# A quantised MLP and a recurrence re-staged on one core: integers two groups ahead, a third PSUM bank, the addition moved to VectorE, a second buffer of mixed inputs

**Profiler page.** The page is one execution under the profiler, slowest core; times in us unless marked ns, Lnnn a source line. Parts: engine busy times, 40 slices in busy tenths (PEclk is TensorE's granted clock), DMA queues, the critical chain, the costliest instruction groups (busy, mean ns, idle before and its releaser), DMA issues. The chain is left out here.

```text
span 2031.1 us, 36723 instructions
## 1 busy us (share of the span) xinstructions
PE 1770.7 (87%) x11506; PEld 1314.9 (65%) x11506; DVE 1348.2 (66%) x4581; ACT 1218.6 (60%) x3343; POOL 488.7 (24%) x718
## 2 busy tenths in 40 slices
PE   6999999999999999699999899999966548885665
PEld 4788888888888888456665577776642236663343
DVE  5666666666666666334231688888858867986996
ACT  3555555555555555322222798998966626763997
POOL 6222222222222221210000343333310052222222
PEclk9999999999999999889999999999989879997897
DMA  8100000000000000140000000000000000000000
GB/s 203 25 1 1 0 0 0 0 0 1 0 1 0 1 0 1 35 185 0 1 1 0 1 1 0 0 0 0 0 1 1 1 0 1 0 1 0 22 32 31
DMA packets 17211, 27.93 MB, mean 14 GB/s; under 512 B 3024, under 2 KB 13904, under 8 KB 16720
## 3 DMA queue, kind: packets, MB, share of 16 engines
q1 hardware_dynamic: 15568, 22.53, 3.2%
q0 software_dynamic: 1536, 4.20, 1.4%
HBM read 22.52 MB, written 4.19 MB: 13 GB/s over the span
## 5 line engine op out<-in xcount | busy, mean ns | idle before, releaser
L505 ACT ACTIVATE t_pr<-t_sm,t_nmx 128x256 f32<-128x256 f32 x512 | 253.2, 496 | 88.9 <-DVE t_nmx L366 88.9
L366 DVE CUSTOM_DVE_ANT_0 t_sm<-t_ring,t_mask 128x256 f32<-128x256 f32 x512 | 181.5, 420 | 149.9 <-issue 99.8
L258 PE MATMUL t_ring<-t_xT,t_wqk 128*128 128x256 f32 x1024 | 234.1, 382 | 0.7 <-ACT t_xT L522 0.7
L258 PEld LDWEIGHTS t_ring<-t_xT,t_wqk 128*128 128x128 f32 x1024 | 191.4, 192 | 25.0 <-ACT t_xT L522 1.1
L514 ACT ACTIVATE t_at<-t_ring,t_bv 128x256 f32<-128x256 f32 x128 | 53.7, 471 | 255.0 <-PE t_ring L303 255.0
L899 ACT ACTIVATE m_hid<-m_psH,m_bias 128x512 f32<-128x512 f32 x64 | 44.0, 687 | 176.5 <-PE m_psH L821 176.5
L383 DVE TENSOR_SCALAR t_pr<-t_pr,t_rsu 128x256 f32<-128x256 f32 x512 | 146.7, 350 | 4.6
L1579 ACT ACTIVATE r_pr<-r_sm,r_nmx 128x256 f32<-128x256 f32 x256 | 130.4, 509 | 14.3 <-DVE r_nmx L1453 14.3
L821 PE MATMUL m_psH<-m_xT,m_w 128*128 128x512 f32 x256 | 123.6, 607 | 8.0 <-ACT m_xT L891 8.0
L528 ACT ACTIVATE t_pT<-t_ring 128x512 f32<-128x512 f32 x256 | 129.3, 581 | 0.0
L278 PE MATMUL t_ring<-t_qk 64*128 64x256 f32 x1024 | 128.1, 389 | 0.8 <-DVE t_qk L375 0.8
(11 more groups left out here) (286 smaller groups left out, 4041.8 us busy)
## 6 DMA issues: line engine op xcount, KB each, us to landing
out_dram<-b_res SPq DMA_DIRECT2D x16, 256.0 KB, 2.1
m_w<-in_mlp_W_dram SPq DMA_DIRECT2D x2, 1024.0 KB, 6.1
m_braw<-in_ter_w_dram SPq DMA_DIRECT2D x2, 1024.0 KB, 14.2
t_tokb<-in_tok_x_dram SPq DMA_DIRECT2D x1, 1920.0 KB, 13.7
t_wqk<-in_tok_Wq_dram SPq DMA_DIRECT2D x4, 256.0 KB, 4.4
t_wqk<-in_tok_Wk_dram SPq DMA_DIRECT2D x4, 256.0 KB, 5.3
t_wv<-in_tok_Wv_dram SPq DMA_DIRECT2D x4, 256.0 KB, 6.0
t_wo<-in_tok_Wo_dram SPq DMA_DIRECT2D x1, 1024.0 KB, 8.1
```

Of the source, the lines that this page charges most:

```text
L258: m = pe.matmul(out[:, j * T:(j + 1) * T], wqk[:, u, j, k, i * P:(i + 1) * P], xT[:, k, :], start=(k == 0), stop=(k == KB - 1))
L366: m = dve.tensor_tensor_reduce(sm[:, i, j, :], ps_in[:, t * T:(t + 1) * T], mask[:, par, t, :], -1.0, UNSET, ALU.add, ALU.min, nmx[:, i, j ...
L505: m = nc.scalar.activation(pr[:, par, i, j, :], sm[:, i, j, :], ACT.Exp, bias=nmx[:, i, j:j + 1], scale=-1.0, accum_out=su[:, i, j:j + 1])
```

**Starting point.**

| engine | busy us | share of the span |
|---|---|---|
| TensorE (PE) | 1770.7 | 87% |
| VectorE (DVE) | 1348.2 | 66% |
| ScalarE (ACT) | 1218.6 | 60% |
| GpSimd (POOL) | 488.7 | 24% |

**Reference program.**

```python
h = h + _L0_ffn_ref(_layernorm(h), ...)    # quantised MLP
h = h + _L1_attn_ref(_layernorm(h), ...)   # recurrence
h = h + _L1_ffn_ref(_layernorm(h), ...)    # ternary MLP

def _act_fake_quant(x, clip_factor):
    scale = jax.nn.sigmoid(clip_factor) * jnp.max(jnp.abs(x)) / QMAX
    return jnp.clip(_ste_round(x / scale), -QMAX - 1.0, QMAX) * scale

# quantised MLP (I = 704)
xq = _act_fake_quant(x, clip_x[0])
gate = jnp.einsum('bsh,ih->bsi', xq, _weight_fake_quant(w_gate))
up = jnp.einsum('bsh,ih->bsi', xq, _weight_fake_quant(w_up))
h = _act_fake_quant(jax.nn.silu(gate) * up, clip_down[0])
return jnp.einsum('bsi,hi->bsh', h, _weight_fake_quant(w_down))

# recurrence
xk = x * time_mix_k + xx * (1 - time_mix_k)     # xx: x shifted by one token; xv, xr alike
k, v, r = proj(xk, Wk), proj(xv, Wv), proj(xr, Wr)
kv = k * v
state = kv_t + decay * state;  o = r_t * (time_first * kv_t + state)
out = (out - mu) / jnp.sqrt(var + LN_EPS) * ln_g + ln_b
return jnp.einsum('btc,dc->btd', out, Wo)

# ternary MLP: bitlinear, gelu, bitlinear
xn = x * jax.lax.rsqrt(mean(x ** 2) + 1e-06)
scale = 127.0 / jnp.clip(jnp.max(jnp.abs(xn), axis=-1, keepdims=True), EPS, None)
```

**Change tried.** In the quantised MLP, the integers of a group are made two groups ahead, in two buffers, with the row scaling spread one tile at a time between the SiLU blocks; gate and up have three PSUM banks each instead of two. The addition into H moves from GpSimd to VectorE, group 0 of the second pass goes tile by tile, and for groups 3, 5 and 7 VectorE clamps in one instruction and ScalarE subtracts the rounding constant. In the recurrence the mixed inputs have two buffers, VectorE's order in a turn changes, and residual and maximum come one batch later. The inverse roots for the ternary MLP are taken on GpSimd batch by batch, and a GELU on one column stands at the start of that block on ScalarE. The diff, cut (declarations and bookkeeping left out):

```diff
         xr = sb("xr", [P, GT, D], BF16)
-        xi = sb("xi", [P, GT, D], BF16)
+        xi = sb("xi", [P, 2, GT, D], BF16)
         xT = sb("xT", [P, 2, KB, W], BF16)
         sil = sb("sil", [P, 2, W], F32)
...
             psX = pw("psX", [P, KB, W], BF16)
-            psG = pw("psG", [P, 2, W], F32)
-            psU = pw("psU", [P, 2, W], F32)
+            psG = pw("psG", [P, 3, W], F32)
+            psU = pw("psU", [P, 3, W], F32)
             psP = pw("psP", [P, 512], F32)
...
                     def turn(g):
-                        need(pe, xi_ready, g + 1)
                         need(pe, xt_ready, g)
+                        if g:
+                            pe.wait_ge(xi_ready, g + GT)
                         for t in range(GT):
+                            if g == 0:
+                                pe.wait_ge(xi_ready, t + 1)
                             for kb in range(KB):
-                                i = pe.transpose(psX[:, kb, t * P:(t + 1) * P], xi[:, t, kb * P:(kb + 1) * P], identb[:, :])
+                                i = pe.transpose(psX[:, kb, t * P:(t + 1) * P], xi[:, g % 2, t, kb * P:(kb + 1) * P],
+                                                 identb[:, :])
                         i.then_inc(xt_done, 1)
...
                                 turn(g + 1)
-                            need(pe, hid_ready, n - 1)
+                            need(pe, hid_ready, n - 2)
                             for out, w, done in ((psG, 0, g_done), (psU, 1, u_done)):
                                 for kb in range(KB):
-                                    i = pe.matmul(out[:, m % 2, :], guT[:, w, kb, m * P:(m + 1) * P],
+                                    i = pe.matmul(out[:, n % 3, :], guT[:, w, kb, m * P:(m + 1) * P],
                                                   xT[:, slot, kb, :], start=(kb == 0), stop=(kb == KB - 1))
                                 i.then_inc(done, 1)
...
+
+                        if g:
+                            act.wait_ge(x_chain, g + GT - 1)
+                        for t in tiles:
                             c = g * GT + t
-                            i = nc.scalar.activation(xq[:, t, :], H[:, c, :], ACT.Identity, bias=nmr[:, c:c + 1],
-                                                     scale=rinv[:, c:c + 1])
-                        i.then_inc(xq_ready, 1)
+                            nc.scalar.activation(xq[:, t, :], H[:, c, :], ACT.Identity, bias=nmr[:, c:c + 1],
+                                                 scale=rinv[:, c:c + 1]).then_inc(xq_ready, 1)

                     def group(g, slot, last):
                         for m in range(IB):
                             n = g * IB + m
                             need(act, g_done, n + 1)
                             need(act, hid_ready, n - 1)
-                            nc.scalar.activation(sil[:, m % 2, :], psG[:, m % 2, :], ACT.Silu, scale=gsc[:, m:m + 1]
+                            nc.scalar.activation(sil[:, m % 2, :], psG[:, n % 3, :], ACT.Silu, scale=gsc[:, m:m + 1]
                                                  ).then_inc(sil_ready, 1)
+                            if m < 2 and g == 0:
+                                scaled_rows(2, (m, ))
+                            if m < 2 and g + 2 < GROUPS:
+                                scaled_rows(g + 2, (m + 2,))
                             if m == 3 and not last:
                                 turned(g + 1, 1 - slot)
-                            if m == 4 and g + 2 < GROUPS:
-                                scaled_rows(g + 2)
+                            if m > 3 and g + 3 < GROUPS:
+                                scaled_rows(g + 3, (m - 4,))

                     act.wait_ge(ready, 1)
-                    scaled_rows(0)
-                    scaled_rows(1)
+                    scaled_rows(0, range(GT))
...
                     def quantise(g):

-                        dve.wait_ge(xq_ready, g + 1)
-                        dve.tensor_scalar(xr[:, :, :], xq[:, :, :], MAGIC, -MAGIC, ALU.add, ALU.add).then_inc(x_chain, 1)
-                        dve.wait_ge(x_chain, g + 1)
-                        need(dve, xt_done, g)
-                        dve.tensor_scalar(xi[:, :, :], xr[:, :, :], QMAX, -QMAX - 1, ALU.min, ALU.max).then_inc(xi_ready, 1)
+                        for n, t in enumerate(range(GT) if g == 0 else (slice(0, GT),)):
+                            done = n + 1 if g == 0 else g + GT
+                            dve.wait_ge(xq_ready, n + 1 if g == 0 else GT * (g + 1))
+                            need(dve, xi_ready, done - 1)
+                            dve.tensor_scalar(xr[:, t, :], xq[:, t, :], MAGIC, -MAGIC, ALU.add, ALU.add).then_inc(x_chain, 1)
+                            dve.wait_ge(x_chain, done)
+                            need(dve, xt_done, g - 1)
+                            dve.tensor_scalar(xi[:, g % 2, t, :], xr[:, t, :], QMAX, -QMAX - 1, ALU.min, ALU.max).then_inc(xi_ready, 1)

                     def hidden(g, m):
                         n = g * IB + m
                         need(dve, sil_ready, n + 1)
                         need(dve, u_done, n + 1)
-                        dve.scalar_tensor_tensor(hid[:, m, bass.ts(g, W)], psU[:, m % 2, :], gsc[:, IB + m:IB + m + 1],
+                        dve.scalar_tensor_tensor(hid[:, m, bass.ts(g, W)], psU[:, n % 3, :], gsc[:, IB + m:IB + m + 1],
...
                             hidden(g, m)
-                            if m == 0 and not last:
-                                quantise(g + 1)
+                            if m == 2 and g + 2 < GROUPS:
+                                quantise(g + 2)

                     c = Chain(dve, d_chain, 0, 0)
...
+            first = GT
+
+            def pieces(g):
+
+                return [slice(t * P, (t + 1) * P) for t in range(first)] if g == 0 else [slice(0, W)]
+
             with nc.Block() as block:
-                @block.gpsimd
-                def _(pool):
-                    for g in range(GROUPS):
-                        pool.wait_ge(sc_done, g + 1)
-                        pool.tensor_tensor(H[:, g * GT:(g + 1) * GT, :], H[:, g * GT:(g + 1) * GT, :], scaled[:, :, :],
-                                           ALU.add).then_inc(r_done, 1)
-
                 @block.vector
                 def _(dve):
                     c = Chain(dve, chain2, 0, 0)
                     dve.tensor_reduce(top[:, :], hmax[:, :, :], AX.XY, ALU.max).then_inc(top2, 1)
-                    c.link(dve.memset(magic[:, :], MAGIC))
+                    dve.memset(magic[:, 0:1], MAGIC)
+                    c.link(dve.memset(magic[:, 1:2], -MAGIC))
                     dve.wait_ge(turned2, 1)
                     dve.tensor_reduce(peak[0:1, :], psP[0:1, 0:P], AX.X, ALU.max).then_inc(peak2, 1)
...
-                        dve.tensor_scalar(q, hid[:, :, g * W:(g + 1) * W], MAGIC + QMAX, -MAGIC, ALU.min, ALU.add
-                                          ).then_inc(clipped, 1)
-                        dve.wait_ge(clipped, g + 1)
-                        dve.tensor_scalar(q, q, -QMAX - 1, None, ALU.max).then_inc(hq_ready, 1)
+                        if g in BY_ACT:
+                            return clamp(g)
+
+                        for n, t in enumerate(pieces(g)):
+                            done = n + 1 if g == 0 else g + first
+                            dve.wait_ge(rounded, done)
+                            need(dve, y_done, g - 2)
+                            q = hq[:, g % 3, :, t]
+                            dve.tensor_scalar(q, hid[:, :, g * W:(g + 1) * W][:, :, t], MAGIC + QMAX, -MAGIC, ALU.min, ALU.add
+                                              ).then_inc(clipped, 1)
+                            dve.wait_ge(clipped, first + len([n for n in range(1, g + 1) if n not in BY_ACT]) if g else done)
+                            dve.tensor_scalar(q, q, -QMAX - 1, None, ALU.max).then_inc(hq_ready[g % 2], 1)
+
+                    def residual(g):
+
+                        dve.wait_ge(y_done, g + 1)
+                        need(dve, summed, g)
+                        for t in range(GT):
+                            i = dve.tensor_tensor(scaled[:, t, :], psD[:, g % 2, t, :], drow2[:, :], ALU.mult)
+                        i.then_inc(sc_done, 1)
+                        dve.wait_ge(sc_done, g + 1)
+                        h = H[:, g * GT:(g + 1) * GT, :]
+                        dve.tensor_tensor(h, h, scaled[:, :, :], ALU.add).then_inc(summed, 1)

                     clip(0)
                     clip(1)
                     for g in range(GROUPS):
                         if g + 2 < GROUPS:
                             clip(g + 2)
-                        dve.wait_ge(y_done, g + 1)
-                        need(dve, r_done, g)
-                        for t in range(GT):
-                            i = dve.tensor_tensor(scaled[:, t, :], psD[:, g % 2, t, :], drow2[:, :], ALU.mult)
-                        i.then_inc(sc_done, 1)
```

(144 more changed lines are left out.)

2 lines of the change are left out of this document (1 added, 1 removed).

**Outcome.** Run time went down by 2.5%.

The changed kernel took 1985.78 us, the median of four runs, against 2036.7 us before (median of four): ratio 0.9751, 95% interval 0.9734 to 0.9768.

The account below looks back on a forecast made before the run. The prediction took VectorE, or a wait on its own path, to set the pace in four successive stretches. Their savings sum to -36 us, from 2036.4 to about 2000 us, range 1988 to 2013 us.

Parts of the forecast that it names:

- MLP, first pass: Gate and up of the quantised MLP: third bank, earlier integers and spread row scaling remove most of VectorE's idle time, -9 us.
- MLP, down pass: Down projection: clips shorten without GpSimd, three groups lose the clip to ScalarE, additions move to VectorE, waits shrink, -10 us.
- steps of the recurrence: Recurrence: second buffer removes the mixing's wait, residual ahead of statistics covers the transposes, -12 us with the last steps.
- filling, and seam to the ternary MLP: Start of recurrence and passage to ternary stage: batch-by-batch roots remove VectorE's 1.68 us wait, recurrence fills sooner, -5 us.
- Middle step of the recurrence: Recurrence: a step of about 10.8 us comes to about 9.9 us, with VectorE then nearly full.
- The strongest way to be wrong: Recurrence: later residual and statistics close a new loop, each of 16 steps 2.5 us longer, about 2040 us; chance slower 0.02.

**Why the prediction was right in kind and too small in size.**

The main cause of the gain: the recurrence and its drain into the ternary MLP lost waits of VectorE. From the start of the recurrence to the first output the time fell by 33.5 us and VectorE's idle time by 31.5 us (53.5 to 22.0), and the quantised MLP gave another 16.7 us. With the quantised MLP alone changed, the kernel took 2018.3 us; with everything, 1985.8 us. So about 32 us come from the last block, where 17 were forecast. The measured time lies 2.2 us below the forecast range of 1988 to 2013 us. The terms, forecast and measured (us):

| term | forecast | measured |
|---|---|---|
| MLP, first pass | -9 | -9.0 |
| MLP, down pass | -10 | -7.7 |
| steps of the recurrence | -12 | -18.2 |
| filling, and seam to the ternary MLP | -5 | -15.3 |

"Kv" is VectorE's product of key and value of a batch, of which there are 16 (0 to 15); a step is the time from one to the next, the filling runs from the recurrence's first statistics to kv 0, the seam from kv 15 to the first output.

**First pass of the MLP, forecast -9 us: right.** From the last scale to the last maximum it went from 87.0 to 78.0 us. VectorE waited 13.6 us for the SiLU before and 1.6 us after; its own work, 67 to 69 us, is now nearly all of the 69.1 us from its first product on. Which of the third bank, the earlier integers and the spread scaling brought that was not tested.

**Down pass, forecast -10 us: right mechanism, 2 us too much.** It went from 55.5 to 47.8 us. The clip that took 3.00 us beside GpSimd's additions takes 0.96 us without them, the addition on VectorE costs 1.22 us a group where at most 1.4 was allowed for, and VectorE's work is 40.9 us, as forecast. What was missed are waits of VectorE that stay: 2.8 us in the first two groups for ScalarE's rounding and 1.8 us before the last group for TensorE, whose last integers come from ScalarE.

**Middle step of the recurrence, forecast 10.8 to 9.9 us by the second buffer: right size, half of the reason.** The middle steps went from 10.79 to 10.00 us, with VectorE busy 98% of the time. The buffer suffices for that, but it is not needed. With the wait of a single buffer put back alone, the step stayed at 10.0 us; with VectorE's old order in a turn put back alone, and with it the shorter lag of residual and maximum, it was 10.07 us; with all put back it was 10.79 us. Buffer and order remove the same wait. What the buffer alone brings is in the filling, 3.3 us, because there the second mixing no longer waits (5.7 us when put back). TensorE's clock has no part in the step: the granted clock was 1.00 in mid-recurrence before and after.

**Recurrence with its last steps -12 us, filling and seam together -5 us: the step that failed.** The prediction took the gain of a middle step for all steps, and for the seam it named one wait, 1.68 us, and gave no sum for the rest of its 5 us. Measured, the steps gave 18.2 us, and filling and seam 15.3 us (4.8 and 10.6 by themselves). Of the steps, the early one from kv 1 to kv 2 alone gave 3.3 us (12.74 to 9.44). Two things more were missed:

- *The last steps.* They carry less work for VectorE, since no statistics or mixing of later batches are left, but before they were no shorter, because VectorE waited for TensorE instead. Without those waits they shrink with their work: the last step took 10.1 us before and 6.7 us after, and the last four 7.3 us less together; VectorE waited 6.8 us in these four before and 0.2 us after. With order and lag put back, 5.1 us of that were lost.
- *The seam.* Ahead of the ternary MLP's first integers VectorE waited for two things that ran side by side: the residual of the batch before the last, which waits for its output projection, and the long root on GpSimd, 4.18 us for 24 columns. These rows are from the timeline of the kernel before:

```profile
1852.26 4.18 POOL L2201 TENSOR_TENSOR b_rs<-b_rs,k_mhalf 128x24 f32<-128x24 f32 x1
1852.54 0.69 DVE L2097 TENSOR_TENSOR H<-lb_Y,H 128x512 f32<-128x512 f32 x1 [2.37 <-PE lb_Y L1965]
...
1858.93 0.61 PE L2229 MATMUL lb_X<-k_identb,b_xi 128*128 128x128 bf16 x4 [6.43 <-DVE b_xi L2344]
...
1861.50 3.78 PE L1965 MATMUL lb_Y<-k_lwo,l_oT 128*128 128x256 f32 x8 [1.11 <-ACT l_oT L2020]
...
1865.32 0.69 DVE L2097 TENSOR_TENSOR H<-lb_Y,H 128x512 f32<-128x512 f32 x1 [6.45 <-PE lb_Y L1965]
```

The later of the two decides when the first scales begin: 12.3 us after kv 15 before, 12.6 us with the long root put back alone, 10.1 us with the old order and lag put back alone, and 6.7 us in the change. TensorE works in program order, and the transposes of those integers stand ahead of the last batch's: before, the transposes began at 1858.9 us, the last output projection only at 1861.5 us, and VectorE waited 6.45 us for it. From kv 15 to the first output it took 54.4 us before, with both; 51.9 us with the root put back alone; 51.5 us with the order and lag put back alone; 43.8 us in the change. Taking away one of the two gives 2.5 to 2.9 us, taking away both gives 10.6 us. The direct wait of 1.68 us that the prediction counted was only what the residual had left visible of the root. Of order and lag it is the lag that counts here: with it kept and the order alone put back, the stretch took 43.3 us. The GELU at the start of the block has no visible part: it moves a table load of 1.28 us on ScalarE out of the seam, but there ScalarE still waited 0.62 us for VectorE behind it.

**The strongest way to be wrong**, a loop through GpSimd, ScalarE and TensorE that makes each step 2.5 us longer, did not come in the change, but a loop was a real danger, between TensorE and VectorE. With the lag kept but the residual back behind the mixing, TensorE waited up to 2.5 us for the residual, because it frees the one PSUM tile of the output projection; the step averaged 11.0 instead of 10.0 us and the kernel took 2003.5 us. The change avoids it by doing the residual right after the scan.

Left open is how much the single buffer's wait costs when it is put back: the median lost 5.2 us, but its four times spread over 6.7 us, and the trace shows 3.3 us. Open too is why the last block's order and lag put back cost 7.7 us at the seam, of which 3.4 us are the later scales; the rest is not split further.

**What to carry to other kernels.**

A wait's idle time is no price: where two remedies hide one wait, either alone brings all of it, and where two delays run side by side ahead of one point, the later one decides, and removing one brings little until the other goes too. So count what the engine would wait for next. Price filling, middle and drain of a software pipeline apart; the steps at the end have less work, and become shorter once they wait for nothing. Giving a stage one more batch of lag in a single-buffered pipeline moves the freeing of that buffer as well, so the stage must then come early in its turn.

**What the runs showed of the hardware.**

VectorE's clip and GpSimd's addition did not share, they took turns. These rows of the kernel before are from the timeline of the down pass:

```profile
1624.26 1.74 DVE L1813 TENSOR_SCALAR q_hq<-q_hid 128x3072 bf16<-128x3072 f32 x1
1624.42 3.80 POOL L1793 TENSOR_TENSOR H<-H,q_scaled 128x1024 f32<-128x1024 f32 x1 [2.23 <-DVE q_scaled L1826]
...
1626.04 3.00 DVE L1816 TENSOR_SCALAR q_hq<-q_hq 128x3072 bf16<-128x3072 bf16 x1
```

The addition, 2.34 us when VectorE was idle, took 3.80 us: 1.46 us longer, about as long as the first clip still ran when it began. The second clip ended at 1629.04 us, 0.82 us after the addition, so nearly all of its 0.96 us lay behind it. The Trainium skill, page "SBUF — State Buffer", section "Who interferes with whom", says that a VectorE instruction in one of its 2-port modes contends with GpSimd: the one that issues first holds the port pair they share for the whole instruction, and the other "fully blocks". The trace agrees on the taking of turns, with these numbers; no row names the mode of the clip.

GpSimd's inverse root grows with the columns: 0.71 us for 2, 1.64 us for 8 and 4.18 us for 24. Cut into pieces of two columns, batch by batch, it cost the recurrence nothing: kv 0 to kv 15 took 144.7 us with the pieces and 144.7 us with the root put back in two parts behind it.

In the drain, where TensorE idled between its groups, the eight matmuls of an output projection took 3.3 to 3.8 us, with a mean granted clock of 0.69 from kv 15 to the first output before and 0.77 after; in mid-recurrence, with TensorE busy and the granted clock at 1.00 (2.4 GHz), they took 1.89 us. The last one before, 3.78 us long, ran at a granted clock of 0.50 (1.2 GHz), which had fallen while TensorE stood idle for 6.43 us. So an estimate of 1.9 us (3.78 less 1.89) of the 6.45 us that VectorE waited for it is the slower clock.
